# Mamba's B and C rows spread from SBUF, its first unit's decays in PSUM, and the expert gate's matmuls among the shared expert's

**Profiler page.** How to read it: one execution, slowest core, us unless ns; L and a number is a source line. 1 busy time by engine, 2 the same in 40 slices (tenths; PEclk the granted TensorE clock), 3 DMA queues, 4 the chain that set the end, 5 groups by cost and what they waited for, 6 DMA issues and landing times. The chain is left out here.

```text
span 317.3 us, 4640 instructions; the slowest of 8 cores (313.9 to 317.3 us)
## 1 busy us (share of the span) xinstructions
PE 289.0 (91%) x1643; PEld 209.2 (66%) x1643; DVE 231.8 (73%) x373; ACT 184.0 (58%) x380; POOL 132.3 (42%) x90
## 2 busy tenths in 40 slices
PE   8998899999689898896998799899999999899997
PEld 7455568677676674453554456677878768897676
DVE  0779899993152699999999997698712577649672
ACT  1868996720046559896899852685252385436320
POOL 0000389650010499959999990353040160001100
PEclk9999999999999589997899799999999999979899
DMA  6935891000000799566649900000000000000000
GB/s 152 208 82 138 204 220 35 26 26 21 0 0 10 137 240 261 127 182 90 132 83 222 254 2 0 3 0 2 1 2 0 0 2 0 2 2 1 1 2 28
DMA packets 18001, 23.01 MB, mean 73 GB/s; under 512 B 4452, under 2 KB 15953, under 8 KB 17882
## 3 DMA queue, kind: packets, MB, share of 16 engines
q1 hardware_dynamic: 17978, 22.72, 30.8%
HBM read 22.37 MB, written 0.33 MB: 72 GB/s over the span
## 5 line engine op out<-in xcount | busy, mean ns | idle before, releaser
L1327 POOL TENSOR_TENSOR mb_bu<-mb_du,mb_b_row 128x864 f32<-128x864 f32 x23 | 47.3, 2072 | 1.2 <-DMA mb_b_row<-bc_scratch 1.2
L447 PE MATMUL tok_ring<-tok_wts,tok_stem_pt 120*96 120x288 f32 (+1 forms) x160 | 41.3, 409 | 3.5 <-DVE tok_wts L711 1.9
L627 POOL TENSOR_TENSOR tok_wts<-tok_wts,tok_coords_b 96x576 f32<-96x576 f32 x7 | 20.9, 2996 | 41.4 <-DVE tok_wts L705 41.4
L1231 ACT ACTIVATE mb_hs<-mb_delta,mb_a_neg 128x288 f32<-128x288 f32 x69 | 30.9, 490 | 9.8 <-DVE mb_prod L1385 6.6
L447 PEld LDWEIGHTS tok_ring<-tok_wts,tok_stem_pt 120*96 120x96 f32 (+1 forms) x160 | 25.3, 163 | 17.0 <-POOL tok_wts L627 2.3
L1309 POOL TENSOR_TENSOR mb_prod_p<-mb_kept,mb_c_row 128x864 f32<-128x864 f32 x15 | 30.2, 2016 | 4.3 <-DVE mb_kept L1377 3.3
L1085 PE MATMUL mb_ps_y<-mb_prod,ident 128*128 128x512 f32 (+1 forms) x64 | 28.1, 564 | 1.0 <-DVE mb_prod L1385 0.9
L1085 PE MATMUL mb_ps_y<-mb_prod_p,ident 128*128 128x512 f32 (+1 forms) x60 | 25.7, 559 | 0.0
L564 ACT ACTIVATE tok_wts<-tok_coords_b,tok_pix_xy 120x576 f32<-120x576 f32 x35 | 25.0, 788 | 0.0
L711 DVE TENSOR_TENSOR tok_wts<-tok_wts,tok_coords_b 120x1152 f32<-120x1152 f32 (+2 forms) x12 | 23.1, 1921 | 0.4
L1377 DVE TENSOR_TENSOR_SCAN mb_kept<-mb_hs,mb_bu 128x864 f32<-128x864 f32 x11 | 21.4, 1944 | 0.4 <-ACT mb_hs L1231 0.4
(11 more groups left out here) (366 smaller groups left out, 621.6 us busy)
## 6 DMA issues: line engine op xcount, KB each, us to landing
mb_c_row<-bc_scratch SPq DMA_DIRECT2D x32, 144.0 KB, 6.8
tok_coords_b<-offset_scratch SPq DMA_DIRECT2D x7, 540.0 KB, 9.5
mb_b_row<-bc_scratch SPq DMA_DIRECT2D x24, 144.0 KB, 7.6
w_exp_w<-in_e_w SPq DMA_DIRECT2D x6, 384.0 KB
tok_w_dcn<-in_dcn_w SPq DMA_DIRECT2D x1, 1152.0 KB, 8.5
w_mlp_w<-in_ffn_w SPq DMA_DIRECT2D x2, 576.0 KB
tok_patches<-in_patches SPq DMA_DIRECT2D x6, 168.0 KB, 4.1
w_inp_w<-in_in_w SPq DMA_DIRECT2D x1, 576.0 KB
```

Of the source, the lines that this page charges most:

```text
L447: return pe.matmul(ps_smp[n % 2][h][:, 0:HALF_SMP], stem_pt[0:rows, n, k, :], wts[n % HAT_RING][0:rows, k, h * HALF_SMP:(h + 1) * HALF_SMP ...
L627: pool.tensor_tensor(w, w, coords_b[0:PT_LAST, n, 1, :], ALU.mult).then_inc(wts_last, 1)
L1231: last = act.activation(out, (delta, delta1)[d][:, k, :], ACT.Exp, scale=a_neg[:, k, s:s + 1])
L1327: pool.tensor_tensor(bu[i % RING][:], du[d][:], b_row[i % ROW_RING][:].unsqueeze(1).to_broadcast([P, DT, TOK]), ALU.mult).then_inc(bu_done, 1)
```

**Starting point.**

| | before |
|---|---|
| measured time, median of 3 runs | 320.25 us (319.14 to 322.06) |
| profiled execution's own time | 318.61 us |
| span in the profile, slowest core | 317.3 us (cores 313.9 to 317.3) |
| busy: TensorE matmul / VectorE / ScalarE / GpSimd | 289.0 / 231.8 / 184.0 / 132.3 us |
| DMA moved, mean rate | 23.01 MB, 73 GB/s |
| loads of B rows / C rows, 144 KB each | 24 / 32 |
| from a row load's issue to its landing, median | B 7.6 us, C 6.8 us |

**Task.**

```python
# Mamba, L = 36 tokens per image, 384 channels, 16 states
u = silu(conv(u)); dt, Bm, Cm = split(u @ xproj_w.T)
delta = softplus(dt @ dt_w.T + dt_b);  A = -exp(A_log)
def step(hst, ins):
    d_t, B_t, C_t, u_t = ins
    hst = exp(d_t[..., None] * A) * hst + (d_t * u_t)[..., None] * B_t[:, None, :]
    y = jnp.einsum('bds,bs->bd', hst, C_t)
    return (hst, y)
y = (ys + u * Dp) * silu(z);  out = y @ out_w.T
# experts
scores = softmax(x @ gate_w.T); groups ranked, 2 of 4 kept, 2 experts of 8 kept
h1 = x @ W1 + B1;  h3 = x @ W3 + B3;  out = swiglu(h1 * h3) @ W2 + B2   # and a shared expert
```

**Patch.**

- `store` and the DRAM scratch `bc_scratch` are gone. A row load reads one row of `dbl`, which lies in one partition of SBUF, 128 times. The first C row is issued one unit later (after B rows 0 and 1).
- Unit 0's decays go to the two banks of `ps_y` in PSUM and no longer to `kept[1]` in SBUF. The third has the first's bank, so ScalarE makes it after the first of unit 0's scans, with one convolution copy before it.
- TensorE makes the other direction's convolution right behind `dt`, and the gates of z after it; ScalarE copies the gates out after unit 5's decays instead of ahead of unit 0's. `xproj(1)` moves from unit 3 to 5, `dt_(1)` from 6 to 8, the first direction's transposes of du (`TURN_AT`, `KEEP_AT`) move later too.
- In the experts the gate's matmuls stand among the thirds of the shared expert's first product; VectorE's steps of the ranking, and the transposes and copy that follow it, move among the tiles.

```diff
@@ -90,8 +90,8 @@
 TURNED_UNITS = (11, 13, 19, 21, 23, 25, 26, 29)
 DECAYS_AT = {11: 6, 13: 11, 19: 16, 21: 19, 23: 20, 25: 23, 26: 26, 29: 28}
 TIMES_B_AT = {11: 9, 13: 11, 19: 18, 21: 18, 23: 20, 25: 22, 26: 25, 29: 26}
-TURN_AT = ((2, 4, 5), (12, 13, 14))
-KEEP_AT = ((5, 6, 7), (13, 15, 17))
+TURN_AT = ((5, 6, 7), (12, 13, 14))
+KEEP_AT = ((6, 7, 8), (13, 15, 17))
 KEPT_RING = 3
 SILU_ORDER = (0, 2, 1)
 
...
@@ -951,20 +951,24 @@
             at = BANK % TP if n in turned else 0
             return hs[n % HS_RING][:, at:at + YCOLS]
 
+        def first_decays(k):
+
+            at = k % 2 * BANK
+            return ps_y[:, at:at + TOK]
+
         @run_on(nc.sync)
         def _(sp):
-            def store(d):
-
-                sp.wait_ge(x_copied, d + 1)
-                sp.dma_start(bcD[d], dbl[d][B_ROW:XP, :]).then_inc(bc_stored, 16)
-                sp.wait_ge(bc_stored, 16 * (d + 1))
+            def spread(d, row):
+
+                r = B_ROW + row
+                return dbl[d][r:r + 1, :].unsqueeze(1).to_broadcast([1, P, TOK])
 
             def load_b(n):
                 (d, s), i = divmod(n, S), plain.index(n)
                 if i >= ROW_RING:
 
                     sp.wait_ge(bu_done, i - ROW_RING + 1)
-                sp.dma_start(b_row[i % ROW_RING][:], bcD[d, s].partition_broadcast(P)).then_inc(b_in[i % ROW_RING], 16)
+                sp.dma_start(b_row[i % ROW_RING][:], spread(d, s)).then_inc(b_in[i % ROW_RING], 16)
 
             def load_c(n):
                 d, s = divmod(n, S)
@@ -972,16 +976,16 @@
                     sp.wait_ge(cp_done, pooled.index(n - ROW_RING) + 1)
                 elif n >= ROW_RING:
                     sp.wait_ge(c_done, own.index(n - ROW_RING) + 1)
-                sp.dma_start(c_row[n % ROW_RING][:], bcD[d, S + s].partition_broadcast(P)).then_inc(c_in[n % ROW_RING], 16)
-
-            store(0)
+                sp.dma_start(c_row[n % ROW_RING][:], spread(d, S + s)).then_inc(c_in[n % ROW_RING], 16)
+
+            sp.wait_ge(x_copied, 1)
             late = [(w, dst, src) for w in later_weights for dst, src in w.sources]
             for n in range(UNITS + C_LAG):
                 if n == S:
-                    store(1)
+                    sp.wait_ge(x_copied, 2)
                 if n in plain:
                     load_b(n)
-                if n == 0:
+                if n == 1:
                     load_c(0)
                 if n > C_LAG:
                     load_c(n - C_LAG)
@@ -1007,7 +1011,9 @@
                     if d == 0:
                         pe.wait_ge(silu_done, i + 1)
                     elif i == 0:
+
                         pe.wait_ge(silu_done, DIR1)
+                        pe.wait_ge(item_copied, 1 + DT)
                     last = pe.matmul(x_banks[d][0:XP, 0:TOK], w_x[:, k, :], u[d][:, k, :], start=i == 0, stop=i == DT - 1)
                 last.then_inc(x_mm, 1)
 
...
@@ -1037,7 +1045,9 @@
 
             def other_conv(k):
 
-                pe.wait_ge(item_copied, 1 if k < 2 else 2)
+                pe.wait_ge(u_copied[k], 1)
+                if k == 2:
+                    pe.wait_ge(item_copied, 1)
                 conv(1, k, free_banks[k % 2]).then_inc(item_mm, 1)
 
             def turn_du(d, t):
@@ -1122,17 +1132,17 @@
             pe.wait_ge(*W.ready)
             xproj(0)
             dt_(0)
-            gates()
             for k in range(DT):
                 other_conv(k)
+            gates()
             for n in range(UNITS):
                 for d in range(2):
                     for t in range(TILES):
                         if n == TURN_AT[d][t]:
                             turn_du(d, t)
-                if n == 3:
+                if n == 5:
                     xproj(1)
-                if n == 6:
+                if n == 8:
                     dt_(1)
                 if n == 8:
                     skips(1)
@@ -1170,11 +1180,11 @@
                 act.activation(u[0][:, k, :], src, ACT.Silu, bias=conv_b[:, k:k + 1]).then_inc(silu_done, 1)
 
             def copy_gates():
-                act.wait_ge(item_mm, 1)
+                act.wait_ge(item_mm, DT + 1)
                 act.activation(z_gate[:].rearrange("p k t -> p (k t)"), free[:, 0:YCOLS], ACT.Copy).then_inc(item_copied, 1)
 
             def copy_conv(k):
-                act.wait_ge(item_mm, 2 + k)
+                act.wait_ge(item_mm, 1 + k)
                 act.activation(u[1][:, k, :], free_banks[k % 2][:, 0:TOK], ACT.Identity, bias=conv_b[:, k:k + 1]
                                ).then_inc(item_copied, 1)
 
@@ -1224,10 +1234,13 @@
                         act.wait_ge(delta_done, k + 1)
                     if n == 0 and k > 0:
                         last.then_inc(first_decay, 1)
+                    if n == 0 and k == DT - 1:
+                        copy_conv(0)
+                        act.wait_ge(first_scan, 1)
                     if n in turned:
                         out = decay[turned.index(n) % 2][:, k, :]
                     else:
-                        out = kept[1][:, k, :] if n == 0 else slot(n)[:, k * TOK:(k + 1) * TOK]
+                        out = first_decays(k) if n == 0 else slot(n)[:, k * TOK:(k + 1) * TOK]
                     last = act.activation(out, (delta, delta1)[d][:, k, :], ACT.Exp, scale=a_neg[:, k, s:s + 1])
                 last.then_inc(decay_done, 1)
 
@@ -1262,23 +1275,21 @@
             exponential(2)
             logarithm(1)
             logarithm(2)
-            copy_gates()
             act.wait_ge(a_done, 1)
             for n in range(UNITS):
                 if n not in turned:
                     decays(n)
+                if n == 0:
+                    copy_conv(1)
                 if n == 1:
-                    copy_conv(0)
-                    copy_conv(1)
-                if n == 2:
                     copy_conv(2)
                 if n == 3:
 
-                    act.wait_ge(item_copied, 1 + DT)
+                    act.wait_ge(item_copied, DT)
                     act.activation(u[1][:], u[1][:], ACT.Silu).then_inc(silu_done, 1)
                     act.preload_act_table_set(EXP_LN)
-                if n == 6:
-                    rows(1)
+                if n == 5:
+                    copy_gates()
                 for d in range(2):
                     for t in range(TILES):
                         if n == KEEP_AT[d][t]:
@@ -1294,6 +1305,8 @@
                         decays(later)
                     if n == TIMES_B_AT[later]:
                         times_b(later)
+                if n == 6:
+                    rows(1)
             act.activation(z_gate[:], z_gate[:], ACT.Silu).then_inc(z_done, 1)
 
         @run_on(nc.gpsimd)
@@ -1440,7 +1453,10 @@
                 else:
                     dve.wait_ge(decay_done, 1)
                     dve.wait_ge(bu_done, 1)
-                last = dve.tensor_tensor_scan(hs[0][:, k * TOK:(k + 1) * TOK], kept[1][:, k, :], bu[0][:, k, :], 0.0, ALU.mult, ALU.add)
+                last = dve.tensor_tensor_scan(slot(0)[:, k * TOK:(k + 1) * TOK], first_decays(k), bu[0][:, k, :], 0.0,
+                                              ALU.mult, ALU.add)
+                if k == 0:
+                    last.then_inc(first_scan, 1)
             last.then_inc(scan_done, 1)
             for n in range(UNITS - 1):
                 if n > 0:
@@ -2185,28 +2201,44 @@
 
         @run_on(nc.tensor)
         def _(pe):
+            def third(i, first, bank, c):
+
+                q = order[i]
+                for g in range(2):
+                    half = slice(g * TH, (g + 1) * TH)
+                    lhs = w13[half, c, q, first, :] if q < QT else ws13[half, c, first, :]
+                    last = pe.matmul(bank[g][0:rows(q), 0:TOK], lhs, featT[half, c, :], start=c == 0, stop=c == THIRDS - 1)
+                return last
+
             def hidden(i, first, bank, sem, read):
 
-                q = order[i]
                 if i >= 1:
                     pe.wait_ge(read, i)
                 for c in range(THIRDS):
-                    for g in range(2):
-                        half = slice(g * TH, (g + 1) * TH)
-                        lhs = w13[half, c, q, first, :] if q < QT else ws13[half, c, first, :]
-                        last = pe.matmul(bank[g][0:rows(q), 0:TOK], lhs, featT[half, c, :], start=c == 0, stop=c == THIRDS - 1)
+                    last = third(i, first, bank, c)
                 last.then_inc(sem, 1)
 
-            def gate():
-
+            def gate(t):
+
+                for c in range(THIRDS):
+                    last = pe.matmul(ps_g[0:TP, t * E:(t + 1) * E], featT[0:TH, c, t * TP:(t + 1) * TP], W_g["w"][:, c, :],
+                                     start=c == 0, stop=c == THIRDS - 1)
+                return last
+
+            def gate_and_first_hidden():
+
+                pe.wait_ge(*W.ready)
+                pe.wait_ge(*feat_done[0])
+                third(0, 0, ps1, 0)
                 pe.wait_ge(*W_g.ready)
```

(67 more changed lines are left out.)

**Outcome.** New time over old: 1.3816, so slower.

The kernel after takes 441.44 us (median of 4 runs, 440.84 to 444.03) against 319.69 us for the kernel before beside it (the three runs of the table ahead and one more): a ratio of 1.3816, 95% interval 1.371 to 1.3923. Forecast were 315.2 us, range 311.5 to 320.5. All cores are alike in this (435.0 to 442.7 us in the profile). The times compared in this document are of executions in which both dies had about the same granted clock; one of 562.11 us, with all rows read from one partition, had 0.712 to 0.734 on cores 0 to 3 against 0.781 to 0.797 on cores 4 to 7 and is left out.

What follows compares the result with a forecast made beforehand. VectorE was taken to bound the Mamba stretch. Scans starting 1.8 us earlier and 3.0 us shorter gave 4.8 us, less 0.5 for copies, plus about 0.7 in the experts: 5.0 us, so 315.2 us, range 311.5 to 320.5.

Steps and rivals of the forecast that it cites:

- VectorE bounds the scan, so what comes earlier in its first unit comes earlier at the end, if no other engine falls behind: Mamba, 116 to 194 us: VectorE busy 76.97 of 78.00 us, so time saved in unit 0 is saved at Mamba's end.
- The 147 GB/s of the old stretch: Rate moved before in the 116 to 194 us stretch, set against the feared limit of reading one SBUF partition.
- The way to slower that was named: Row loads: 16 queues read one SBUF partition, 4.1 us a row, 230 us instead of 85, end near 465; chance 0.17.
- The scans start 1.8 us earlier: Mamba's unit 0: scans start near 107.9 us instead of 109.66, once VectorE's own earlier steps end at 107.88.
- The three scans take 2.6 us and not 5.6, as their decays are in PSUM: Mamba's unit 0: thirds about 0.7 us each, sum 2.6 with a short wait, 3.0 us less than 5.61.
- Mamba 4.3 us less: Mamba: 4.8 us from earlier and shorter unit 0 scans, 0.5 us taken back for copies among the first units.
- Experts 0.7 us less: Experts: 1.58 us of gate matmuls and 0.59 us of wait partly give way to shared expert's work, about 0.7 us.

**Why the prediction was wrong.**

**The main cause.** Each B or C row lies in one partition of SBUF, and its transfer reads that partition 128 times. Four adjacent partitions share one way out, and it gave 27 GB/s, whether one of them or all four were read: with all rows read from four adjacent partitions the kernel took 536.98 us, with all from one partition 534.46 us, with each transfer spread over 16 partitions 310.61 us. Alone on that way a row of 144 KB takes 5.46 us. A B row and the C row behind it mostly lie 13 partitions apart and overlap (52 GB/s where they follow each other, 27 where rows of one kind do), so a row costs 3.84 us on average; 56 of them take 215 us, where VectorE had needed about 80. VectorE idled 125.1 us ahead of its C products, and the span grew by 125.4. With the rows' loads through DRAM put back and the rest of the change kept, the kernel took 312.72 us (ratio 0.9768); with the new source alone put into the kernel before, 444.38 us.

The Trainium skill ("SBUF — State Buffer", Door 1: The DMA port swizzle) puts partitions 0 to 3 and 32 to 35 on one of 16 ports and gives 27.6 GB/s for a transfer on partitions 0 to 3. The traces agree: 27 GB/s for partitions 32 to 35, and for 32 alone.

Point by point:

- *VectorE bounds the scan, so what comes earlier in its first unit comes earlier at the end, if no other engine falls behind.* This step failed, through its condition. The sum left the row loads as fast as they had been from DRAM and put their new source at nothing, though every one of the 56 rows had it. What it left out measured 128.7 us (441.44 us against 312.72 us with the loads through DRAM put back). The 147 GB/s of the old stretch was a rate from DRAM and said nothing of a source in one partition.
- *The way to slower that was named* was this one: 16 queues on one partition, 4.1 us a row, 230 us for 56, an end near 465 us. Measured were 3.84 us, 215 us and 441.44 us. That the source would bound the rows was right (for four adjacent partitions together, as the runs show), and its chance, 0.17, far too low: the old trace's rows from DRAM could neither show such a limit nor speak against it. That its size came out near is luck. The 4.1 us were the landing of a row from DRAM; a row from SBUF takes 5.46 us where it has the path alone, 56 one after another 306 us, and only the overlap of B and C rows, which the prediction did not have, brought that down to 215 us. The Trainium skill's figure ("SBUF — State Buffer", Door 1: The DMA port swizzle), which the prediction set beside its own, makes an estimated 5.3 us a row, and the 5.46 us of the trace agree with it.
- *The scans start 1.8 us earlier.* From `dt`'s first matmul to the first scan it was 8.3 us before (median of the eight cores; 9.2 on core 1, whose rows the forecast used) and 7.2 us with the DRAM path put back: 1.1 us earlier.
- *The three scans take 2.6 us and not 5.6, as their decays are in PSUM.* They took 2.10 to 2.27 us on every core of that run. But 5.61 us was core 1's time; over the eight cores of the kernel before it was 2.06 to 7.03 us, with the decays in SBUF on all. Core 1 and then core 4, before:

```profile
L1443 DVE TENSOR_TENSOR_SCAN mb_hs<-mb_kept,mb_bu x3: 767/2509/2514, 109.7 to 112.8; 128x288 f32<-128x288 f32 x3
L1327 POOL TENSOR_TENSOR mb_bu<-mb_du,mb_b_row x23: 2002/2017/2469, 109.8 to 188.7; 128x864 f32<-128x864 f32 x23
```
```profile
109.68 2.60 DVE L1443 TENSOR_TENSOR_SCAN mb_hs<-mb_kept,mb_bu 128x288 f32<-128x288 f32 x3 [1.62 <-ACT mb_kept L1231]
112.34 7.93 POOL L1327 TENSOR_TENSOR mb_bu<-mb_du,mb_b_row 128x864 f32<-128x864 f32 x4 [1.98 <-DMA mb_b_row<-bc_scratch]
```

  On core 1 GpSimd's next products begin at 109.8 us, beside the scans, and two scans take 2.5 us each; on core 4 they begin at 112.34 us, after the scans, which take 2.60 us together. So the reason that the prediction gave, two SBUF operands while GpSimd works, is borne out by these cores. No run changed it alone. The Trainium skill ("SBUF — State Buffer", SBUF: two separate sides) says that VectorE with two SBUF inputs and a GpSimd operation that reads SBUF exclude each other; these rows agree.
- *Mamba 4.3 us less.* With the DRAM path put back, the time from `dt`'s first matmul to VectorE's gating of the output fell from 93.4 to 89.0 us (medians of the eight cores, 4.3 us unrounded; on core 0 it was 93.2 before and 94.1 then). The size is right and in part luck. On core 4, where the scans had been short already, it fell as far, from 93.2 to 88.7 us; there VectorE's waits of 1.1 us for GpSimd and 2.3 us for ScalarE behind the scans shrank to 0.4 us.
- *Experts 0.7 us less.* From the stage's first matmul to the end of the span it was 37.7 us before and 34.9 us with the DRAM path put back (medians; 35.9 to 39.4 and 34.8 to 35.0 over the cores), so the term was sized too small. Part of that goes with TensorE's granted clock, which was 0.84 to 0.97 in the stage's first 24 us before and 1.00 on all cores with the DRAM path put back; on the three cores with 0.97 before, the stage had taken 35.9 to 36.1 us, 1.0 to 1.2 us more than the median after.

**What to carry to other kernels.**

Before a DMA's source is moved from DRAM into SBUF, count how many partitions one transfer reads and how far apart they and those of the next transfer lie, and divide the bytes that leave them by the rate of one path (27 GB/s here), for all transfers and not for the first alone. A broadcast of one SBUF row to 128 partitions moves 128 times its bytes through one path: use it where one row is wanted at once, or let a transfer draw on many partitions (16 were enough here). In a profile, a high DMA share beside a low GB/s line is the sign of it.

**What the runs showed of the hardware that was not expected.**

- Four adjacent partitions share one path of 27 GB/s, and rows of one queue that lie 13 partitions apart get nearly two: 52 GB/s where B and C rows follow each other, 27 where rows of one kind do. Over all 56 rows, with their late weights between them, the average was 38 GB/s. How wide the group that shares a path is, beyond four and below 16, was not measured.
- The DMA engines' busy share stays at 0.74 to 0.86 while they move 27 GB/s, and it was 0.86 too in the run with 16 source partitions, at 185 GB/s.
- With 16 source partitions, a row from SBUF lands in 4.2 us (median) and one from DRAM in 7.3 to 7.8 us, in kernels that are otherwise the same; the first one's 310.61 us is the shortest of all here, from one run.
- TensorE's granted clock in the scan was 0.72 in the kernel after, with TensorE busy 103.81 of 215.10 us, and 0.98 in the run with 16 source partitions, busy 63.13 of 74.20 us. In the kernel after, TensorE itself waited 78.8 us for VectorE's products, so the lower clock goes with the waits; that it costs little is argued and was not tested.
